# Two more comparison levels in the rounding correction of a quantizer (levels=4 to levels=6)

**Trace summary.** One profiled execution on the slowest core, in us unless ns is written; L12 is line 12 of the kernel. 1 busy time (PEld: TensorE's weight loads), 2 busy tenths in 40 slices (PEclk: granted clock), 3 DMA queues, 4 the chain that ended last, 5 costly groups with the idle time before them and its releaser, 6 DMA issues.

```text
span 2940.2 us, 19168 instructions; the slowest of 8 cores (2924.6 to 2940.2 us)
## 1 busy us (share of the span) xinstructions
PE 1337.6 (45%) x4188; PEld 434.4 (15%) x4270; DVE 1444.1 (49%) x1547; ACT 786.9 (27%) x1164; POOL 71.4 (2%) x128
## 2 busy tenths in 40 slices
PE   0666756666666660000002255554445454545553
PEld 0112212212212210000000011111111111111111
DVE  2233343343443443455511466666666666666664
ACT  0001011111111000000000455555545454555542
POOL 1000000000000001110100000000000000000000
PEclk9887877777877765555555677777676667777776
DMA  3310000000000005677884011111111111101111
GB/s 85 129 64 0 11 11 15 19 11 19 14 11 22 4 7 155 192 216 248 281 196 91 10 22 27 29 29 25 27 27 27 27 27 26 28 21 27 29 26 29
DMA packets 203435, 166.42 MB, mean 57 GB/s; under 512 B 173625, under 2 KB 178490, under 8 KB 199227
## 3 DMA queue, kind: packets, MB, share of 16 engines
q1 hardware_dynamic: 186716, 82.34, 10.9%
q0 software_dynamic: 16608, 82.85, 9.2%
HBM read 100.09 MB, written 29.36 MB: 44 GB/s over the span
## 4 chain that ended last, share of the span: by engine, by line
DVE 39%; PEldq 13%; issue 12%; DMA 12%; SPq 10%; ACT 9%; PEld 3%; DVEq 2%; ACTq 1%; POOLq 0%; POOL 0%
PEldq L175 12%; DVE g2s L882 8%; DMA wqf<-w 8%; SPq L1010 6%; DVE Pb L656 5%; ACT d2s L875 3%; DVE f2s L872 3%; DVE xq2o L888 2%; DVE d2s L885 2%; SPq L837 2%; DVE wqb L804 2%; DVE st_mu L510 1%; SPq L830 1%; DMA xp<-sc_xp 1%; DVEq L175 1%
## 5 line engine op out<-in xcount | busy, mean ns | idle before, releaser
L980 PE MATMUL pj<-wq1T,xq1T 128*128 128x512 bf16 x1002 | 361.4, 497 | 556.8 <-DMA xq1T<-xq 298.7
L1019 PE MATMUL yc<-wq2T,xq2Tc 128*128 128x512 bf16 x1005 | 286.2, 424 | 115.4 <-DMA xq2Tc<-xq2o 97.2
L882 DVE SCALAR_TENSOR_TENSOR g2s<-d2s,g2s 128x1024 bf16<-128x1024 bf16 x224 | 274.5, 1226 | 27.8 <-issue 1.6
L980 PEld LDWEIGHTS pj<-wq1T,xq1T 128*128 128x128 bf16 x1024 | 108.8, 115 | 813.5 <-issue 770.5
L934 ACT ACTIVATE t<-xp 128x1024 f32<-128x1024 bf16 x16 | 16.9, 1056 | 511.5 <-PEq L175 476.5
L1019 PEld LDWEIGHTS yc<-wq2T,xq2Tc 128*128 128x128 bf16 x1024 | 105.3, 104 | 293.0 <-issue 220.8
L598 PE MATMUL pj<-Wg,xnT 128*128 128x512 bf16 x279 | 108.2, 553 | 75.5 <-DVEq L175 74.6
L515 ACT ACTIVATE st_mu<-st_mu 128x1 f32<-128x1 f32 x34 | 6.9, 203 | 488.7 <-DVEq L175 488.7
L598 PE MATMUL yc<-Wg,xnT 128*128 128x512 bf16 x562 | 135.5, 380 | 3.6 <-issue 0.2
L665 PE MATMUL pj<-Pb,s_winv 128*128 128x512 bf16 x193 | 96.0, 567 | 89.0 <-DVEq L175 88.6
L779 PE MATMUL ps_g<-wtot,s_ones_sq_f 128*128 128x1 f32 x4 | 1.1, 348 | 288.9 <-DVEq L175 288.9
(11 more groups left out here) (181 smaller groups left out, 2052.8 us busy)
## 6 DMA issues: line engine op xcount, KB each, us to landing
wqf<-w POOLq DMA_DIRECT2D x64, 512.0 KB, 4.0
wqf<-w POOLq DMA_DIRECT2D x16, 2048.0 KB, 11.7
wf<-W_in SPq DMA_DIRECT2D x8, 1536.0 KB, 7.3
xr<-x_own POOLq DMA_DIRECT2D x16, 512.0 KB, 4.1
sc_wq<-wqb SPq DMA_DIRECT2D x32, 256.0 KB, 2.1
sc_wq<-wqb SPq DMA_DIRECT2D x8, 1024.0 KB, 5.0
xq2Tc<-xq2o SPq DMA_TRANSPOSE x512, 2.3
out<-outb SPq DMA_DIRECT2D x16, 512.0 KB, 2.7
```

Source lines behind the costliest of these rows:

```text
L882: tn = sch.op("vector", (lambda lv: lambda e: e.scalar_tensor_tensor(gbuf[:, 0:width], dbuf[:, 0:width], 0.5 + lv, gbuf[:, 0:width], OP.is ...
L980: (lambda ss, dc, h: lambda e: e.matmul(pshalf("pj", h), xq1T[:, dc * 128:(dc + 1) * 128], wq1T[dc][:, ss * 1024 + h * 512: ss * 1024 + (h ...
L1019: (lambda k, q, oc, kb: lambda e: e.matmul(pshalf("yc1", oc), xq2Tc[kb][:, q * 128:(q + 1) * 128], wq2Tc[k * 8 + q][:, oc * 512:(oc + 1) * ...
```

**Starting point.**

| quantity | value |
|---|---|
| time, median of 3 runs | 2937.07 us (2936.34 to 2947.28) |
| profiled execution, its own time | 2941.77 us |
| its span, first to last instruction, slowest core | 2940.2 us |
| spans of the 8 cores | 2924.6 to 2940.2 us |
| PE / DVE / ACT busy, share of the span | 45% / 49% / 27% |
| mean granted TensorE clock, 8 cores | 0.699 to 0.704 |

**Reference program.**

```python
def rmsnorm(x, w):
    v = jnp.mean(jnp.square(x), axis=-1, keepdims=True)
    return x * jax.lax.rsqrt(v + 1e-8) * w
def activation_quant(x):
    scale = 127.0 / jnp.clip(jnp.max(jnp.abs(x), axis=-1, keepdims=True), 1e-5, None)
    return jnp.clip(jnp.round(x * scale), -128, 127) / scale
def weight_quant(w):
    scale = 1.0 / jnp.clip(jnp.mean(jnp.abs(w)), 1e-5, None)
    return jnp.clip(jnp.round(w * scale), -1, 1) / scale
def bitlinear(x, norm_w, w):
    return jnp.einsum('bsd,hd->bsh', activation_quant(rmsnorm(x, norm_w)), weight_quant(w))

x = _layernorm(x + attn(x))                 # 16384 rows of 1024
h = bitlinear(x, norm1_w, w1)               # to 4096
h = act_scale * jnp.square(jax.nn.relu(h)) + act_bias
y = bitlinear(h, norm2_w, w2)               # back to 1024
out = _layernorm(x + y)
```

**Patch.** The argument `levels` of the quantization of `h` goes from 4 to 6. Each level beyond the first is one pass of VectorE over 128x1024 elements (line 882): it compares the size of the remainder `d` with 0.5 + lv and adds the result to `g`. Levels of 4 make three such passes for a chunk, levels of 6 make five. There are 64 chunks on a core.

```diff
@@ -966,7 +966,7 @@
             stat["m2"][:, tp_:tp_ + 1], it2s[itp[0]], f2s[0], g2s[0],
             d2s[0], 1024,
             (Sst[tp_]["tok_t2"][k], Sst[tp_]["tm2"], F(f"it{itp[0]}"),
-             F(f"xq2o{k % 3}")), levels=4)
+             F(f"xq2o{k % 3}")), levels=6)
         free[f"it{itp[0]}"] = tq2
         itp[0] ^= 1
         free[f"t2f{k}"] = tf2
```

**Outcome.** Run time went up by 5.6%.

With levels of 6 the kernel takes 3106.28 us (median of 8 runs, 3102.8 to 3112.3), against 2941.74 us (median of 8 runs) for the kernel before: ratio 1.0562, 95% interval 1.0549 to 1.0576, slower by 164.5 us. The forecast was 3106 us, with 169 us of difference; the median of the kernel before over all 8 runs lies 4.7 us above the 2937.07 us of its first three runs, from which the forecast started.

The account below looks back on a forecast made before the run. The prediction took the chain of waits through VectorE as the bound: 161 us for fifteen full tiles plus about 8 us for the last, 169 us on top of 2937 us, gave 3106 us, range 3094 to 3118 us.

Parts of the forecast that it names:

- A pass costs 1.34 us, not the 1.23 us of its row: VectorE's comparison passes: one is 1.23 us long, the next starts 1.34 us after it, so a chunk grows by 2.68 us.
- All four chunks of a tile are on the chain, 10.7 us for a tile: Tile loop: four chunks at 2.68 us each lengthen a full tile by 10.7 us, fifteen tiles by 161 us.
- VectorE's idle third does not take the passes up: Tile loop: VectorE is busy for only 195.74 of 300 us, yet the new passes still lengthen the chain of waits.
- The sync queue hides a part in the last tile: Last tile: 41.66 us of transposes hide some passes; 2.7 us for the first chunk plus 5 us more, about 8 us.
- The wait ahead of the last quarter's statistics gets filled and gives nothing back: VectorE's wait of 2 to 4 us there gets filled, but runs beside the transposes, so it saves nothing.
- TensorE's clock may sag: With a sparser TensorE the clock may sag a little, costing at most a few microseconds.
- The sum: Whole kernel: 161 us from fifteen full tiles and about 8 us from the last make 169 us.
- The strongest opposite: Tile loop: sync queue sets the pace, 172 us of passes fall into VectorE's idle time, 2937 us stays; same: chance 0.01.

**Why the prediction was right.**

The main cause: two more passes of VectorE in each of 64 chunks stand in VectorE's order on the chain that sets the end, and each costs its start-to-start time of 1.34 us, nearly in full in 15 tiles and in part in the last one. 128 x 1.34 = 172 us is the ceiling, and 164.5 us was measured (2941.74 to 3106.28 us).

- *A pass costs 1.34 us, not the 1.23 us of its row.* Right. After the change the passes start 1.34 to 1.35 us apart, and from one finished chunk to the next it is 14.92 us where it had been 12.23 us. The Trainium skill bears on the length of one: "VectorE: DVE Perf Modes", section "The TRN2 errata", gives (N+151)/0.96 ns for an fp32 tensor_tensor, an estimate of 1224 ns at N = 1024. The trace has 1225 ns for the fp32 tensor_tensor of line 1039, which agrees, and the same 1225 ns for this bf16 scalar_tensor_tensor, while the bf16 tensor_tensor of line 885 took 692 ns.
- *All four chunks of a tile are on the chain, 10.7 us for a tile.* Right. A tile took 10.55 us longer (90.61 against 80.05 us, the mean of thirteen), and the fastest tiles of the two kernels are 10.8 us apart (90.16 against 79.39 us).
- *VectorE's idle third does not take the passes up.* Right, and it depends wholly on the place. Thirty of the passes put into VectorE's wait for ScalarE cost nothing (ratio 1.0001, 0.9989 to 1.0012); the same thirty one step earlier cost 43 us (1.0138, 1.0122 to 1.0155). Neither VectorE's sum of work nor the data that hangs on the passes sets the price. With levels of 6 in the last chunk alone, without the last tile, the kernel took 38 us more (1.0125, 1.0108 to 1.0143), against 40 by count.
- *The sync queue hides a part in the last tile, which grows by 8 us and not by 10.7.* Right: the queue's 32 transposes there went from 41.66 to 47.30 us, 5.6 us against the 5 of the sum, with 2.7 us ahead of them, 8.3 us together.
- *The wait ahead of the last quarter's statistics gets filled and gives nothing back.* Right. VectorE's idle time for ScalarE there fell from 80.7 to 47.6 us, beside the transposes and not on the chain.
- *TensorE's clock may sag.* It did: the mean granted clock of the eight cores was 0.699 to 0.704 before and 0.689 to 0.693 after. A matmul of the first weight took 534 ns on average instead of 497. No cost of it shows: the tiles grew by less than the passes alone, not by more.
- *The sum.* 169 us against 164.5 measured, which the interval of the ratio (161.5 to 169.4 us) holds. Most of the few microseconds between them is the tile, 10.55 and not 10.7 us, fifteen times. Thirteen tiles of before differed among themselves by up to 1.5 us (79.39 to 80.88 us); the larger part of that lies in single slow transposes, since the last chunk's eight took 9.41 us of the chain in the fastest tile and 10.51 us in the slowest. What makes them slow was not tested. That the forecast of 3106 us met 3106.28 us so closely is in part luck: its start was 4.7 us too low and its difference 4.5 us too high.

The strongest opposite, that the sync queue sets the pace, was wrong for this change, but a second limit is near in the other direction. With two passes fewer in each chunk the kernel won 77.8 us, less than half of 172. I had forecast 93 us for that, 6.0 us for a tile, with the sync queue as the next limit; a tile gained 5.1 us. What I had missed was a relay between ScalarE, TensorE and VectorE. In the last quarter ScalarE reads the result of the quarter before, TensorE multiplies the last one into the same buffer, and ScalarE and VectorE take its statistics. This ended after the next tile's load had landed: ScalarE, which had waited for that load 14 times (34.9 us), now waited 6 times (3.9 us). The chain of waits ran through the relay in nine of 14 tiles and through the sync queue in five. ScalarE was busy for only 165 of 300 us. The part of the relay between ScalarE and VectorE also held each middle chunk, one with a quarter's statistics behind it, at 11.58 us where I had counted 9.5; by count this alone would have cost nothing, since the way from the first finished chunk to the last takes 30.0 us with it and three chunks' transposes take 30.6. So three limits lie close together behind VectorE; what each would cost alone was not tested. In a middle chunk the kernel before has an estimated 0.65 us between VectorE's time and that of the relay (12.23 against 11.58 us). The passes added on VectorE cost nearly their full price; the same number taken away paid less than half of it.

**What to carry to other kernels.**

Price an added instruction by where it stands in its engine's order, not by how idle the engine is: find its neighbours on the chain of waits, take the start-to-start time between them, and multiply. The Trainium skill ("Perfetto Trace Analysis", section "Identifying the Most-Contended Engine") calls occupancy a fair measure for VectorE of how close one is to its roofline; here VectorE set the pace at 65% busy, and the same thirty passes cost 43 us or nothing by their place. Before you take the price backwards, as the gain of removing such work, look for the chain that comes next, also through an engine that is half idle: a relay of short instructions between engines has a length of its own, here 11.58 us for a chunk.

**What the hardware showed beside this.**

- A comparison pass over 1024 bf16 elements took 1.225 us as scalar_tensor_tensor and 0.427 us as tensor_scalar (line 879). Two bf16 tensors multiplied by tensor_tensor took 0.692 us. All three are bf16, so in these rows the kind of instruction makes the difference, and not the type.
- A DMA transpose of 128x128 took the sync queue 1.27 to 1.28 us from issue to issue as a rule in the kernels here, 10.2 us for a chunk. With two passes fewer in each chunk the queue was the limit in part of the tiles (41.30 us for 32 transposes in one of them) while the DMA engines were busy for 0.12 of the time.
